# T2 cast and split earlier, S1q's low part in halves, and a drain on GpSimd before the last stage

### What is the reference?

```python
x = layernorm(x + self_attention(x))          # 8 x 128 x 512
# cross-attention, eps inside the norm, w_q and w_k 4096 x 512
xr = x * rsqrt(mean(x * x) + EPS) * ln_weight
h_q = (xr @ w_q.T).reshape(b, lq, 32, 128)
h_k = (ctx @ w_k.T).reshape(b, lk, 32, 128)
h_v = (ctx @ w_v.T).reshape(b, lk, 32, 128)
score = einsum('bqhd,bkhd->bhqk', h_q, h_k) + position_bias
score = softmax(where(mask, score, -inf))
out = einsum('bhqk,bkhd->bqhd', score, h_v).reshape(b, lq, 4096) @ w_out.T
x = layernorm(x + out)
x = layernorm(x + experts(x))
```

### What was edited?

The cast of T2 moves on ScalarE from behind the copy of the transposed probabilities to ahead of the exponentials, and the low part of T2 moves on VectorE from behind the normalisation to right behind the masked scores, ahead of the sums C11. GpSimd's subtraction for S1q's low part, one instruction of 128x1024, becomes two of 128x512, and its two waiters count two. GpSimd gets a drain between its last mask sum of the last group and its wait for the experts' inputs.

```diff
 def q_first_split():
     hi_of(quarter(xnT[0], 0, 1), area(2))
-    nc.gpsimd.tensor_tensor(quarter(xnT[1], 0, 1), area(2), f32(quarter(xnT[0], 0, 1)), ALU.subtract)\
-        .then_inc(s_s1q, 1)
+    for c in range(2):
+        nc.gpsimd.tensor_tensor(quarter(xnT[1], 0, 1)[:, c], area(2)[:, c], f32(quarter(xnT[0], 0, 1))[:, c],
+                                ALU.subtract).then_inc(s_s1q, 1)
...
 q_first_split()
-pool.wait_ge(s_s1q, 1)
+pool.wait_ge(s_s1q, 2)
...
 first_half(NG - 1)
+pool.drain()
 pool.wait_ge(s_experts_in, 16 * len(EXPERT_INPUTS))
...
 # ScalarE, plain_step
+if s == 3 and seven_next:
+    hi_op(g + 1, "T2")
 exps(n, s, first)
...
 if s == TILES - 1 and seven_next:
     copy_prT(n - 1, False)
-    hi_op(g + 1, "T2")
...
 # VectorE, plain_step
 if s == 3 and seven_next:
+    lo_op(g + 1, "T2")
     sum_c11(g + 1, 0)
     sum_c11(g + 1, 1)
 ...
 normalise(n, s, link)
 ...
-if s == 3 and seven_next:
-    lo_op(g + 1, "T2")
...
 # TensorE, product_5
-pe.wait_ge(s_s1q, 1)
+pe.wait_ge(s_s1q, 2)
```

### Where does the old version spend its time?

One profiled execution on the slowest core, in us unless ns is written; L12 is line 12 of the kernel. 1 busy time (PEld: TensorE's weight loads), 2 busy tenths in 40 slices (PEclk: granted clock), 3 DMA queues, 4 the chain that ended last, 5 costly groups with the idle time before them and its releaser, 6 DMA issues.

```text
span 1076.8 us, 20565 instructions
## 1 busy us (share of the span) xinstructions
PE 1030.2 (96%) x6354; PEld 894.6 (83%) x6354; DVE 761.8 (71%) x2269; ACT 500.6 (46%) x1377; POOL 472.6 (44%) x567
## 2 busy tenths in 40 slices
PE   7899988999989999999999999999999999999995
PEld 6678767888778888888888888988888888988884
DVE  5799989664747676757677676767676767577883
ACT  4888886453424343534443434444343434343421
POOL 7676676599934232423324242424242424232242
PEclk9999999999999999999999999999999999999998
DMA  4302001235265556473737464646465564736001
GB/s 153 128 12 60 2 1 66 80 126 195 69 227 185 177 180 215 140 238 125 253 135 238 148 222 159 223 170 213 147 217 180 176 221 135 239 110 248 5 20 59
DMA packets 44845, 158.72 MB, mean 147 GB/s; under 512 B 4737, under 2 KB 21505, under 8 KB 32129
## 3 DMA queue, kind: packets, MB, share of 16 engines
q0 software_dynamic: 14240, 103.82, 28.0%
q1 hardware_dynamic: 30560, 54.37, 15.0%
HBM read 148.73 MB, written 9.44 MB: 147 GB/s over the span
## 4 chain that ended last, share of the span: by engine, by line
PE 79%; DVE 10%; issue 4%; POOL 3%; ACT 2%; DMA 2%; POOLq 0%; SPq 0%; DVEq 0%; ACTq 0%
PE bank L1946 25%; PE bank L760 20%; PE bank L2108 16%; PE bank L2095 5%; PE bank L2078 5%; PE bank L2126 3%; PE bank L2085 2%; DVE sm L481 2%; DMA ring<-block_sums 1%; POOL sm L322 1%; DVE alpha L557 1%; DMA stage<-in_wq 1%; ACT pr L1339 1%; PE bank L2164 1%; PE bank L686 1%
## 5 line engine op out<-in xcount | busy, mean ns | idle before, releaser
L1339 ACT ACTIVATE pr<-sm,nmx 128x128 f32<-128x128 f32 x256 | 99.8, 391 | 176.2 <-DVE nmx L1594 172.7
L1048 POOL TENSOR_TENSOR bm<-mask,bias 128x512 f32<-128x512 f32 x64 | 84.5, 1321 | 162.3 <-DVE nmx L1594 159.7
L1644 DVE TENSOR_TENSOR acc<-acc,bank 128x512 f32<-128x512 f32 x128 | 86.2, 684 | 80.1 <-PE bank L2108 80.1
L1077 POOL TENSOR_TENSOR pool_gate<-eps 128x1 f32<-128x1 f32 x95 | 37.6, 396 | 239.5 <-PE bank L1946 239.5
L1946 PE MATMUL bank<-ring,wqk_hi 128*128 128x512 f32 x392 | 111.0, 405 | 7.1 <-DVE wqk_lo L1612 4.1
L1612 DVE TENSOR_TENSOR wqk_lo<-qk_raw,wqk_hi 128x512 fp32r<-128x512 f32 x98 | 106.2, 1085 | 8.5 <-ACT wqk_hi L1369 8.5
L1332 ACT COPY v<-bank 128x256 f32<-128x256 f32 x124 | 45.9, 370 | 128.6 <-PE bank L760 81.8
L2108 PE MATMUL bank<-wo_hi,at_hi 128*128 128x512 f32 x256 | 101.2, 395 | 0.3 <-DVE acc L1644 0.3
L2108 PE MATMUL bank<-wo_hi,at_lo 128*128 128x512 f32 x256 | 100.5, 392 | 0.5 <-DVE at_lo L1606 0.5
L2108 PE MATMUL bank<-wo_lo,at_hi 128*128 128x512 f32 x256 | 100.6, 393 | 0.0
L1606 DVE TENSOR_TENSOR at_lo<-bank,at_hi 128x512 fp32r<-128x512 f32 x64 | 44.0, 688 | 64.5 <-ACT at_hi L1353 64.5
(11 more groups left out here) (296 smaller groups left out, 2611.1 us busy)
## 6 DMA issues: line engine op xcount, KB each, us to landing
ring<-block_sums POOLq DMA_DIRECT2D x96, 1024.0 KB, 5.2
qk_raw<-in_wqk SPq DMA_DIRECT2D x56, 256.0 KB, 5.3
o_raw<-in_wo SPq DMA_DIRECT2D x16, 512.0 KB, 3.3
v_raw<-in_wv SPq DMA_DIRECT2D x15, 512.0 KB, 4.5
block_sums<-stage SPq DMA_DIRECT2D x6, 512.0 KB, 4.1
acc<-in_x POOLq DMA_DIRECT2D x1, 2048.0 KB, 8.1
qk_raw<-in_wqk SPq DMA_DIRECT2D x4, 512.0 KB, 6.3
bias<-in_bias SPq DMA_DIRECT2D x16, 128.0 KB, 2.1
```

Source lines behind the costliest of these rows:

```text
L1048: nc.gpsimd.tensor_tensor(bm[:, s % 2], mask[:, HALF * (s // HG):HALF * (s // HG + 1), :], bias[:, i:i + 1, :].broadcast_to([P, HALF, T]), ...
L1077: nc.gpsimd.tensor_tensor(pool_gate[:, BLOCKS.index(name):BLOCKS.index(name) + 1], eps[:, 0:1], eps[:, 0:1], ALU.add)
L1339: e = nc.scalar.activation(pr[:, s % 2, k], sm[:, s % 2, k], ACT.Exp, bias=nmx[:, s % 2, k:k + 1], accum_out=sums[:, s % 2, k:k + 1])
L1644: nc.vector.tensor_tensor(acc[:, b], acc[:, b], PX[b % 2][:], ALU.add).then_inc(s_acc, 1)
```

### How fast was the old version?

| what | value |
|---|---|
| time, median of 3 (range) | 1077.29 us (1076.8 to 1078.42) |
| profiled execution: its own time, its span | 1079.05 us, 1076.8 us |
| granted TensorE clock, mean | 0.992 |
| busy share PE, DVE, ACT, POOL | 96%, 71%, 46%, 44% |
| ScalarE's cast of T2 in step 3 of group 1 | from 295.99 us, 0.62 us |
| ScalarE's exponentials of that step | from 293.97 us |
| the two sums C11 on VectorE there | from 293.85 and 294.45 us, 0.68 us each |
| VectorE's negated maximum (L1594) there, and in the next step | 2.20 us, 0.17 us |
| end of the last arithmetic on any engine | 1068.5 us |

### What happened to the run time?

Run time went down by 1.0%.

| | before | after |
|---|---|---|
| time, median (range) | 1077.05 us (1076.8 to 1078.42, 4 runs) | 1066.13 us (1064.48 to 1068.66, 4 runs) |
| ratio after to before, 95% interval | | 0.9898 [0.9879, 0.9916] |
| profiled execution: own time, span | 1079.05, 1076.8 us | 1065.68, 1063.5 us |
| mean granted TensorE clock | 0.992 | 0.998 |

A forecast was written before the change was run, and what follows sets the result against it. TensorE was taken to bound the kernel nearly everywhere, with GpSimd's drain setting the end; 1077.3 - 3.1 (T2) - 5.9 (drain) = 1068.3 us. It predicted 1068.4 us, range 1066.8 to 1073.0.

The forecast's parts named there:

- The drain term: At the kernel's end, an early GpSimd drain takes the DMA issues' share, SyncE sets the end: 5.9 us saved, likely, not certain.
- The T2 term: Group 1, step 3: TensorE, waiting 4.11 us for T2's low part, starts at 294.3 to 295.3, not 298.06: about 3.1 us saved.
- Most of it should stay: After T2's product, following operands hang on TensorE's own progress, so most of the about 3.1 us saved should stay.
- credited with moving the stretch forward: Group 1, step 3: subtraction's first half ends near 292.8, negated maximum near 292.9, T2's low part at 293.6 or 294.3.
- The fall-back of a slower kernel: Final drain keeps 8.68 us, next block-sum DMA wait gives back 3 us and one more: 1078.3 us; slower, chance 0.02.

### Why was the prediction right about the parts and short on one term?

- **Main cause.** The kernel is 10.9 us faster, and that is two savings that add. The larger comes from the drain at the end: GpSimd's final drain fell from 8.68 to 0.66 us, and from the last arithmetic to the end of the span it takes 2.4 us in place of 8.3, so 5.9 us; the drain alone took the kernel to 0.9935 [0.9917, 0.9954] of its time. The other comes from T2, a sum of weight blocks: TensorE stood 4.11 us until T2's low part was there, and 0.25 us after the change. With T2's cast and low part early, the subtraction in halves and no early drain, the kernel took 0.9959 [0.9945, 0.9973]. Alone the two save 7.0 and 4.4 us, together 10.9.
- **The drain term, 5.9 us, was right, and so was its reason.** The forecast was that the drain works off what the DMA issues left, and that an early one does it in a stretch in which GpSimd idles. With 16 small loads added behind the early drain, the final drain took 1.97 us, 0.082 us for each; the kernel before had 98 GpSimd issues, which at that price come to 8.0 us, and 8.0 us is what the final drain lost. The early drain itself, 9.4 us, cost nothing inside 23.1 us of idle time.
- **The T2 term, 3.1 us, was mis-sized; this is the step that failed.** It measured 4.4 us by the times of the kernel without the early drain, and 4.6 us in the profiled pair, from the scores of step 3 to the first product of group 2's own steps (3.9 and 0.7). First, the forecast let T2's product start anywhere from 294.3 to 295.3 us and took 3.1 us, a start near 295.0. Against the scores it moved by 3.9 us, the near end, since the second half of the subtraction did not hold up T2's low part. Second, the sum priced the wait by its length alone. Behind the wait the granted clock was 0.58 for 4 us. From T2's product for the queries to that for the keys it took 6.75 us in the kernel before (298.06 to 304.81), 7.67 with the drain alone and 6.76 with the halves alone, all three with a wait of 4.1 to 4.3 us, and 5.24 us with T2 early and the subtraction whole, at full clock. The slow stretch cost 1.5 to 2.4 us. With 4.4 to 4.6 us for the T2 term and 5.9 for the drain, 1077.05 us becomes 1066.6 to 1066.8; the 0.4 to 0.6 us from there to the measured 1066.13 are less than the spread of its runs (1064.48 to 1068.66).
- **"Most of it should stay" held only in part.** The forecast tied the next operands to TensorE's progress. One was not: the load of S2k, a sum of activation blocks for the keys, is issued by GpSimd behind the subtraction. With T2 early and the halves the keys' product waits for it, 0.56 us in the changed kernel and 0.99 us in the one without the drain. That is why the clock's 1.5 us or more shows up as 0.7.
- **The subtraction in halves was credited with moving the stretch forward, and brought nothing that can be measured.** Alone the halves gave 0.9999 [0.9989, 1.0009]; taken out of the whole change they left 0.9902 against 0.9898. They end VectorE's negated maximum 1.1 us sooner. Alone, the next VectorE instruction then lost the time to GpSimd's mask sum; with T2 early, the product for the keys still starts 10.5 to 10.9 us after the scores with halves, and 10.8 us without. With T2 early the second half takes 1.80 us beside T2's low part, where it takes 1.29 us with the halves alone, and GpSimd issues S2k's load 5.2 us after the scores in place of 4.5. So T2's product comes sooner and the load that the keys' product needs comes later.
- **The fall-back of a slower kernel did not happen.** It wanted the final drain to keep its 8.68 us and the later wait for a block sum's DMA to grow. The drain fell, and the wait did not clearly grow: 2.60, 1.66 and 1.71 us in the three traces without T2 early, 1.54 to 2.52 us in the five with it.

What stays open: how much of the median's difference is spread between executions. The start of step 3's scores alone, in code that is the same in all, lies between 287.8 and 289.9 us in the eight traces. The low clock behind the later DMA wait comes and goes too, and it alone is worth some 1.6 us of an execution: from the product behind that wait to the next scores it took 5.84 or 5.85 us where the clock fell, and 4.22 to 4.26 us where it did not.

### What carries over to other kernels?

An engine's drain at the end of a program is work that can be on the path: look for the last engine to drain, and if it is GpSimd and it issued DMAs, give it a drain in an idle stretch between its last DMA and its last work, as it took 5.9 us off here. Price a long TensorE wait with the slow stretch behind it, not by its length alone: here a wait of 4.1 to 4.3 us cost 1.5 to 2.4 us more behind it, set against the same products at full clock. Where one wait is shortened, look up which load is issued behind the work that was moved or cut, because it is the next to end last.

### What did the runs show of the hardware?

**GpSimd's drain grows with its DMA issues since the drain before.** It took 8.68 us behind 98 issues of 1024 or 2048 KB, 1.97 us behind 16 of 8 KB and 0.66 us behind none, all transfers long landed: 0.082 us for each issue, large or small. The 0.66 us hold little more than the last GpSimd instruction, 0.53 us, which still ran when the drain started.

**VectorE can stand for as long as GpSimd is busy, even for several of its instructions.** In the changed kernel with the early drain left out, the product that normalises the probabilities, 0.69 us in the changed kernel, took this (timeline of both engines):

```profile
293.30 5.61 DVE L1602 TENSOR_TENSOR pr<-pr,rsum 128x512 f32<-128x512 f32 x1
...
293.83 1.30 POOL L1048 TENSOR_TENSOR bm<-mask,bias 128x512 f32<-128x512 f32 x1
295.08 0.19 POOL L1077 TENSOR_TENSOR pool_gate<-eps 128x1 f32<-128x1 f32 x1
...
295.22 0.58 POOL L1078 DMA_DIRECT2D ring<-block_sums  x1
...
295.82 1.29 POOL L1166 TENSOR_TENSOR qk_raw<-qk_raw 128x512 f32<-128x512 f32 x1
...
297.05 1.29 POOL L1048 TENSOR_TENSOR bm<-mask,bias 128x512 f32<-128x512 f32 x1
```

It ended at 298.91 us, behind five GpSimd instructions in a row, the last of which ended at 298.34 us. In the kernel with the 16 added loads it took 5.60 us. In the changed kernel it started just as far behind GpSimd's DMA issue, 0.1 us, and took its 0.69 us, so what decides between the two is not shown. The C11 sums, which read one operand from PSUM, took 0.67 to 0.69 us each, also beside the running subtraction. The Trainium skill's page "SBUF — State Buffer", section "SBUF: two separate sides", says that VectorE, with two operands in SBUF or in certain fast modes, and GpSimd take a shared pair of ports for a whole instruction, and that the one that comes second waits. The traces agree: the negated maximum took 2.20 us beside one long subtraction, 1.12 us beside its first half and 0.17 us with GpSimd free. That a VectorE instruction can lose to five GpSimd instructions one after the other, of which it had started ahead of the first, is more than the page says.

**The granted clock after waits of TensorE.** It fell behind the waits for T2 of 4.11, 4.13 and 4.28 us (the kernel before, the drain alone, the halves alone), and behind the later DMA wait where that was 2.60, 2.52 or 2.38 us. It stayed at 1.00 where the DMA wait was 2.16, 1.98, 1.71, 1.66 or 1.54 us, and behind T2 waits of 1.31 and 1.32 us, those of the two kernels with T2 early and the subtraction whole. The Trainium skill's page "TensorE: Matmul & The Clock Gate", section "Part 1: The HAM clock gate", gives two levels, 1.2 and 2.4 GHz, and says that the throttled one is the default and that activity releases it. The traces agree: a 128x512 output matmul started every 0.43 us behind the 2.60 us wait and every 0.23 us a few microseconds later.
